# Two transformer layers with routed experts on one core: separate staging of keys and queries, full double buffers for raw weights and activations, rows turned inside the first expert layer

### What is the reference?

```python
def _L0_attn_ref(x, Wq, bq, Wk, bk, Wv, bv, Wo, bo):   # 16 heads of 8
    q = _rope_headaxis((x @ Wq.T + bq).reshape(b, s, h, d)) / jnp.sqrt(jnp.float32(d))
    k = _rope_headaxis((x @ Wk.T + bk).reshape(b, s, h, d))
    v = (x @ Wv.T + bv).reshape(b, s, h, d)
    ...                                  # keys within 32 positions of a query
    probs = jax.nn.softmax(scores, axis=-1)
    return ctx @ Wo.T + bo
def _L0_ffn_ref(x, router_W, router_b, ln_g, ln_b, W1, b1, W2, b2):
    w, idx = jax.lax.top_k(x @ router_W + router_b, 2)
    ...                                  # h: x normalised, with ln_g and ln_b of the expert
    a = jax.nn.gelu(jnp.einsum('bseh,ehf->bsef', h, W1) + b1, approximate=False)
    y = jnp.einsum('bsef,efh->bseh', a, W2) + b2 + x[:, :, None, :]
    return jnp.einsum('bseh,bse->bsh', y, gates)
def _L1_attn_ref(x, wq, wk_down, wv_down, wk_up, wv_up, wo):  # 8 heads of 128, causal
    ...
def _L1_ffn_ref(hidden_states, gate_w, w1, b1, w2, b2):       # top 1 of 8, relu
    ...
x = L0_attn_x
xn = _layernorm(x, axis=-1)
x = x + _L0_attn_ref(xn, ...) + _L0_ffn_ref(xn, ...)
xn = _layernorm(x, axis=-1)
x = x + _L1_attn_ref(xn, ...) + _L1_ffn_ref(xn, ...)
```

### Which lines change?

In layer 0 keys and queries are staged in two separate places: for pairs 0 and 1 in the tile buffers `trr`, for pairs 2 and 3 in the end of `pt`, which the exponentials also write. In layer 1 they are staged in free parts of the stacks. The raw expert weights get two buffers of a whole expert (both matrices) instead of two of one matrix, and four experts instead of three are split ahead on GpSimd in layer 0. The activation `a` gets two buffers. `turn_rows` of the next tile moves from behind `w1` to between its second and third matmul.

```diff
-EXPERT_STEPS = ({1 + 3 * i: e for i, e in enumerate(range(3, E))}, {1 + 2 * i: e for i, e in enumerate(range(2, E))})
+EXPERT_STEPS = ({2 + 3 * i: e for i, e in enumerate(range(4, E))}, {1 + 2 * i: e for i, e in enumerate(range(2, E))})
...
-        raw2 = sb("raw", [P, 2, FF])
+        raw2 = sb("raw", [P, 2, 2 * FF])
...
-        a, tx, ys, xrow = cut(tr, (1, FF), (2, P), (YSLOT, P), (NSLOT, ROW))
+        a, tx, ys, xrow = cut(tr, (2, FF), (2, P), (YSLOT, P), (NSLOT, ROW))
...
-        staged = aw[:, 2 * PTOK:].rearrange("p (v t) -> p v t", v=2)
-        made = ((staged, staged), (staged, kst[:, KV1:, :], qst[:, H1:H1 + 2, :]))
+        before_tiles = tuple(halves(trr[:, FF + 2 * PTOK * k:FF + 2 * PTOK * (k + 1)]) for k in range(2))
+        in_pt = tuple(halves(pt[:, 3 * 2 * PTOK + 2 * PTOK * k:3 * 2 * PTOK + 2 * PTOK * (k + 1)].bitcast(F32R)) for k in range(2))
+        in_stacks = (qst[:, H1:H1 + 2, :], kst[:, KV1:, :], qst[:, H1 + 2:H1 + 4, :])
+        def made(n, p, k):
+            if n == 1:
+                return in_stacks[k]
+            return (before_tiles if isinstance(p, int) and p <= 1 else in_pt)[k]
...
@@ load_experts (SyncE)
-                    at_least(sp, s.w_lo, 2 * (E * n + e) - 1)
-                    sp.dma_start(raw2[:, 0, :], w1[e]).then_inc(s.w_raw[0], 16)
-                    at_least(sp, s.w_lo, 2 * (E * n + e))
-                    sp.dma_start(raw2[:, 1, :].rearrange("p (c m) -> p c m", c=FC),
-                                 w2[e].rearrange("(c p) m -> p c m", p=P)).then_inc(s.w_raw[1], 16)
+                    if E * n + e >= 2:
+                        sp.wait_ge(s.w_lo, E * n + e - 1)
+                    sp.dma_start(raw2[:, e % 2, 0:FF], w1[e]).then_inc(s.w_raw[e % 2], 16)
+                    sp.dma_start(raw2[:, e % 2, FF:].rearrange("p (c m) -> p c m", c=FC),
+                                 w2[e].rearrange("(c p) m -> p c m", p=P)).then_inc(s.w_raw[e % 2], 16)
...
-                        load_experts(n, (3, 2)[n], (4, 3)[n])
+                        load_experts(n, (4, 2)[n], (6, 4)[n])
...
-                        if it == 0 and i - 1 in EXPERT_STEPS[n] and EXPERT_STEPS[n][i - 1] + 1 < E:
-                            e = EXPERT_STEPS[n][i - 1] + 1
+                        if it == 0 and i - 1 in EXPERT_STEPS[n] and EXPERT_STEPS[n][i - 1] + 2 < E:
+                            e = EXPERT_STEPS[n][i - 1] + 2
...
@@ round_made (ScalarE), layer 0
-                            at_least(act, s.made_out[1 - k], 16 * (p + k))
+                            at_least(act, s.made_out[k], 16 * p)
...
@@ hidden (ScalarE)
-                        act.wait_ge(l.at_done, tile_count(n, it, t))
-                        act.activation(a[:, 0, :], HB[:], func).then_inc(l.gelu_done, 1)
+                        act.wait_ge(l.at_done, buffer_count(n, it, t))
+                        act.activation(a[:, t % 2, :], HB[:], func).then_inc(l.gelu_done, 1)
...
@@ exponentials (ScalarE), layer 0
+                            if tiles and tiles != LAST_TILES[n] and b == 0 and u in (4, 6):
+                                act.wait_ge(s.made_out[(u - 4) // 2], 16 * (it + 2))
...
@@ pair (ScalarE), ahead of its first rows
+                    if tiles and n == 0:
+                        for k in range(2):
+                            act.wait_ge(s.made_out[k], 16 * (it + 1))
...
@@ w1 (TensorE)
                         mm_(HB[:], xh[:, t % 2, :], wt[:, bass.ds(w + FF, FF)], start=False, stop=False)
+                        if t + 1 < tiles:
+                            turn_rows(t + 1)
                         mm_(HB[:], xl[:, t % 2, :], wt[:, bass.ds(w, FF)], start=False, stop=False)
...
                                 weights[t + 1] = weights_at(t + 1)
-                                turn_rows(t + 1)
```

More of the change, by code:

```diff
@@ L219, in build @@
         vt = cnf[:, 0:PTOK]
-        tr = sb("tr", [P, FF + 2 * P + YSLOT * P + NSLOT * ROW])
+        tr = sb("tr", [P, 2 * FF + 2 * P + YSLOT * P + NSLOT * ROW])
         trr = sb("trr", [P, 4 * FF + 4 * P], F32R)
@@ L240, in build @@
         kst, qst = sb("kst", [P, G0, PTOK], F32R), sb("qst", [P, H0, PTOK], F32R)
-        aw = sb("aw", [P, 4 * PTOK], F32R)
+        aw = sb("aw", [P, 6 * P], F32R)
         wq0h, wq0l, wk0h, wk0l, wv0h, wv0l = (aw[:, x * P:(x + 1) * P] for x in range(6))
@@ L249, in build, with halves @@
         rwh, rwl = sb("rwh", [P, P], F32R), sb("rwl", [P, P], F32R)
-        staged = aw[:, 2 * PTOK:].rearrange("p (v t) -> p v t", v=2)
-        made = ((staged, staged), (staged, kst[:, KV1:, :], qst[:, H1:H1 + 2, :]))
+        def halves(t):
+            return t.rearrange("p (v t) -> p v t", v=2)
+        before_tiles = tuple(halves(trr[:, FF + 2 * PTOK * k:FF + 2 * PTOK * (k + 1)]) for k in range(2))
[5 more added lines that the diff above has]
+            return (before_tiles if isinstance(p, int) and p <= 1 else in_pt)[k]
         made_w = (((wk0h, wk0l), (wq0h, wq0l)),
@@ L267, in build @@
         ln = sb("ln", [P, 5, NT])
-        vrow, vcol = sb("vrow", [16, P]), sb("vcol", [P, 16])
+        vrow, vcol = tr[0:16, NT * ROW + P:NT * ROW + 2 * P], sb("vcol", [P, 16])
         V_BQ, V_RB, V_GATE, V_BROT = 0, 3, 4, 12
@@ L460, in _ @@
             sp.dma_start(wvu, d['L1_attn_wv_up']).then_inc(s.w1load, 16)
-            load_experts(0, 0, 1)
+            load_experts(0, 0, 2)
             sp.wait_ge(s.zero, 4)
@@ L485, in store_made @@
                 sp.wait_ge(s.made_lo, MADE_BASE[n] + MADE[n] * it + k + 1)
-                sp.dma_start(to.rearrange("v r t -> r v t"), f32(made[n][k][rows])).then_inc(s.made_out[k], 16)
+                sp.dma_start(to.rearrange("v r t -> r v t"), f32(made(n, it, k)[rows])).then_inc(s.made_out[k], 16)
             def fill_stacks(n, it, b):
@@ L563, in _ @@
             empty_slots(0)
-            load_experts(0, 1, 3)
+            load_experts(0, 2, 4)
             for n in range(2):
@@ L569, in _ @@
                 if n == 0:
-                    load_experts(1, 0, 1)
+                    load_experts(1, 0, 2)
                 for k in range(NSLOT):
@@ L578, in _ @@
                 if n == 0:
-                    load_experts(1, 1, 2)
                     sp.wait_ge(s.zero, 16)
@@ L591, in _ @@
         def _(pool):
-            pool.memset(vrow[:], 0.0).then_inc(s.zero, 1)
+            pool.memset(vrow, 0.0).then_inc(s.zero, 1)
             pool.memset(rw, 0.0).then_inc(s.zero, 1)
@@ L607, in split_rest @@
                 for e in range(first, end):
[L608 to L611, removed]
+                    pool.wait_ge(s.w_hi, E * n + e + 1)
+                    pool.tensor_tensor(wt1[:, e, 1, :], raw2[:, e % 2, 0:FF], f32(wt1[:, e, 0, :]), ALU.subtract)
+                    pool.tensor_tensor(wt2[:, e, :, 1, :], raw2[:, e % 2, FF:].rearrange("p (c f) -> p c f", c=FC),
                                        f32(wt2[:, e, :, 0, :]), ALU.subtract).then_inc(s.w_lo, 1)
-            split_rest(0, 0, 3)
+            split_rest(0, 0, 4)
             for n in range(2):
@@ L671, in round_experts @@
                 for e in range(first, end):
[L672 to L675, removed]
+                    act.wait_ge(s.w_raw[e % 2], 32 * (4 * n + e // 2 + 1))
+                    act.activation(wt1[:, e, 0, :], raw2[:, e % 2, 0:FF], ACT.Copy)
+                    act.activation(wt2[:, e, :, 0, :], raw2[:, e % 2, FF:].rearrange("p (c f) -> p c f", c=FC), ACT.Copy).then_inc(s.w_hi, 1)
             act.wait_ge(s.vec_ps, 1)
@@ L686, in _ @@
                 act.activation(wqT[:, i * 512:(i + 1) * 512], S[:, i, :], ACT.Copy).then_inc(s.wqT_sb, 1)
-            round_experts(0, 0, 1)
+            round_experts(0, 0, 2)
             act.wait_ge(s.w1_ps, 1)
@@ L690, in _ @@
             act.activation(wf1[:].rearrange("p s c -> p (s c)"), S[:, 2, 256:512], ACT.Copy).then_inc(s.w1_sb, 1)
-            round_experts(0, 1, 2)
             def route_0():
@@ L725, in round_made @@
                     def round_made(p, k):
-                        to = made[n][k][:, 0, :]
+                        to = made(n, p, k)[:, 0, :]
                         act.wait_ge(s.made_ps, MADE_BASE[n] + MADE[n] * p + k + 1)
@@ L787, in pair @@
                         if n == 0:
-                            round_experts(0, 2, 3)
+                            round_experts(0, 2, 4)
                         (route_0, route_1)[n]()
@@ L877, in _ @@
             pe.wait_ge(s.vload, 16 * 5)
-            nc.tensor.transpose(M[:, 0:16], vrow[:], ident[0:16, 0:16]).then_inc(s.vec_ps, 1)
+            nc.tensor.transpose(M[:, 0:16], vrow, ident[0:16, 0:16]).then_inc(s.vec_ps, 1)
             pe.wait_ge(s.vec_sb, 1)
@@ L1083, in turn_hidden @@
                         for c in range(FC):
-                            x_ = nc.tensor.transpose(AT[:, c * P:(c + 1) * P], a[:, 0, c * P:(c + 1) * P], ident)
+                            x_ = nc.tensor.transpose(AT[:, c * P:(c + 1) * P], a[:, t % 2, c * P:(c + 1) * P], ident)
                         x_.then_inc(l.at_done, 1)
```

(8 more changed lines are left out.)

### What does the profiler show before the change?

How to read it: one execution, slowest core, us unless ns; L and a number is a source line. 1 busy time by engine, 2 the same in 40 slices (tenths; PEclk the granted TensorE clock), 3 DMA queues, 4 the chain that set the end, 5 groups by cost and what they waited for, 6 DMA issues and landing times.

```text
span 655.1 us, 11959 instructions
## 1 busy us (share of the span) xinstructions
PE 484.0 (74%) x4093; PEld 373.8 (57%) x4094; DVE 364.3 (56%) x868; ACT 245.3 (37%) x428; POOL 140.2 (21%) x143
## 2 busy tenths in 40 slices
PE   1832874868978688886887988476667997997992
PEld 1621752657756466764665766354445766776762
DVE  7618880147731335662225663968646657756754
ACT  1422213334355614347354434450351450460350
POOL 7113773001211010211110223304500111111110
PEclk9855555989998788999878999985588999998997
DMA  7965595220122030111220005137663152152004
GB/s 213 163 98 161 153 166 103 72 60 22 32 92 65 9 75 5 31 63 51 69 61 12 24 19 167 33 91 175 194 171 69 48 162 61 30 162 71 11 14 138
DMA packets 74299, 55.91 MB, mean 85 GB/s; under 512 B 15085, under 2 KB 65656, under 8 KB 74248
## 3 DMA queue, kind: packets, MB, share of 16 engines
q1 hardware_dynamic: 70728, 47.95, 30.5%
q0 software_dynamic: 3520, 7.27, 3.7%
HBM read 32.98 MB, written 21.87 MB: 84 GB/s over the span
## 4 chain that ended last, share of the span: by engine, by line
PE 46%; DVE 22%; ACT 11%; DMA 9%; issue 8%; SPq 1%; POOL 1%; ACTq 0%; DVEq 0%; POOLq 0%
PE S L820 15%; PE M L820 7%; PE XY L820 6%; DVE vm L1512 3%; PE HB L1074 3%; PE AT L1084 3%; DMA raw<-in_L_ffn_w 2%; DMA kd<-aw 2%; DMA raw<-in_L_ffn_W 2%; PE HB L1075 2%; PE HB L1077 2%; PE HB L1076 2%; ACT pt L770 2%; DVE cn L1512 2%; ACT tr L743 2%
## 5 line engine op out<-in xcount | busy, mean ns | idle before, releaser
L820 PE MATMUL S<-cb 128*128 128x320 bf16 (+2 forms) x448 | 119.0, 318 | 44.7 <-ACT pt L770 16.8
L634 POOL DMA_INDIRECT ytok<-tr x62 | 59.2, 956 | 404.8 <-DVE tr L1535 404.8
L1526 DVE TENSOR_TENSOR trr<-AT,trr 128x512 fp32r<-128x512 f32 x62 | 42.7, 689 | 87.5 <-ACT trr L760 87.5
L820 PE MATMUL S<-kst,qst 96*128 96x160 f32 (+2 forms) x384 | 86.8, 347 | 0.0
L820 PEld LDWEIGHTS S<-cb 128*128 128x128 bf16 x448 | 41.6, 109 | 78.4 <-issue 27.8
L820 PE MATMUL XY<-wt,trr 128*128 x496 | 70.4, 285 | 10.9 <-DVE trr L1522 10.9
L820 PE MATMUL S<-qst,kst 98*128 98x320 f32 (+1 forms) x192 | 76.1, 482 | 0.0
L820 PEld LDWEIGHTS XY<-wt,trr 128*128 128x128 f32 x496 | 62.1, 192 | 19.1 <-issue 19.1
L820 PEld LDWEIGHTS S<-kst,qst 96*128 96x128 f32 x384 | 67.6, 232 | 3.8
L820 PE MATMUL M<-pt,vm 128*32 128x160 f32 (+2 forms) x768 | 48.3, 322 | 13.3 <-DVE cn L1514 6.6
L743 ACT ACTIVATE tr<-XY,gbt 128x128 f32<-128x128 f32 x39 | 17.8, 457 | 100.8 <-PE XY L1067 100.8
(11 more groups left out here) (247 smaller groups left out, 864.1 us busy)
## 6 DMA issues: line engine op xcount, KB each, us to landing
qst<-qd SPq DMA_DIRECT2D x24, 256.0 KB
raw<-in_L_ffn_W SPq DMA_DIRECT2D x16, 256.0 KB, 2.9
raw<-in_L_ffn_w SPq DMA_DIRECT2D x16, 256.0 KB, 2.9
tr<-xbuf SPq DMA_DIRECT2D x62, 65.0 KB, 2.1
kst<-kd SPq DMA_DIRECT2D x24, 128.0 KB
qst<-qd SPq DMA_DIRECT2D x96, 32.0 KB
wt<-ytok SPq DMA_DIRECT2D x12, 256.0 KB, 4.4
xbuf<-trr SPq DMA_DIRECT2D x1, 2496.0 KB, 18.9
```

Source lines behind the costliest of these rows:

```text
L634: pool.indirect_dma_start(ytok[n], bass.IndirectOffsetOnAxis(ap=xrow[:, k, P:P + 1].bitcast(I32), axis=0), ys[:, t % YSLOT, :], None).then ...
L820: return mm_(o, w, x, start=start, stop=stop, skip_group_check=True)
L1526: V.tensor_tensor(al[:, t % 2, :], AT[:], f32(ah[:, t % 2, :]), ALU.subtract).then_inc(l.lo_done, 1)
```

### How fast was the old version?

| | |
|---|---|
| time, median of 3 runs | 654.08 us (653.66 to 658.5) |
| the profiled execution's own time | 656.89 us |
| its span | 655.1 us |
| TensorE matmul busy | 484.0 us (74%) |
| VectorE busy | 364.3 us (56%) |
| ScalarE busy | 245.3 us (37%) |
| GpSimd busy | 140.2 us (21%) |
| chain that ended last | PE 46%, DVE 22%, ACT 11%, DMA 9%, issue 8% |
| mean granted TensorE clock | 0.854 |

### What was predicted before the run?

The prediction took TensorE, at 74% of the span, to bound the kernel, and its idle waits on the path as winnable. Terms of 9, 8, 3 + 4 and 5 us summed to 29: 654 - 29 = 625 us, between 608 and 642.

### Faster or slower?

Run time went down by 8.8%.

The kernel after takes 598.59 us, median of 4 runs (594.25 to 605.28), against 653.87 us (651.57 to 658.5) in the same runs of the kernel before: a ratio of 0.9124, 95% interval 0.9044 to 0.9205. The execution of 605.28 us was a slow one, and every ratio here compares fast executions alone, so it differs a little from the quotient of the medians. The profiled execution took 597.48 us, its span is 595.7 us, the mean granted TensorE clock rose from 0.854 to 0.896.

What follows compares the result with a forecast made beforehand.

Steps and rivals of the forecast that it cites:

- with gelu earlier, part of the 16.8 us for the exponentials: 3 + 4 us: Two activation buffers: TensorE's 4.0 us wait before next first layer goes, part of its exponentials wait; 3 + 4 us.
- The row is now turned two matmuls earlier: 8 us: Layer 0 tiles: the earlier turn covers about 0.4 us of each of 27 waits, 10.9 us together; saves 8 us.
- Queries wait until the keys are stored: 9 us: Layer 0's opening pair: separate staging removes TensorE's 11.8 us wait for the queries' split behind the keys' store; 9 us.
- Two experts load whole: 5 us: Layer 1: loads alternate with rounding and splitting on the chain; of some 16 us of loads, 5 us counted.
- The feared other side: First pair's saving only moves, exponentials wait for stores, turning rows early delays hidden layers: 664 us; slower given 0.03.

### Why was the prediction wrong?

The forecast was faster, 625 us with a range of 608 to 642; the kernel took 598.59 us, so the direction was right and the gain, 55 us, nearly twice the 29 us of the sum. The main cause of the measured outcome is the second activation buffer: put alone into the kernel before, it gave a ratio of 0.947, about 35 us of 654.

**The step that failed: "with gelu earlier, part of the 16.8 us for the exponentials: 3 + 4 us".** This is the term for the second activation buffer: 3 us of TensorE's wait for gelu ahead of the next first layer, and 4 us of its wait for the exponentials. The mechanism was named, and the term was mis-sized: 7 us where 35 to 38 were measured (38 us when, with the rows turned in their old place, the second buffer was taken away). Three things were missed.

- The two waits were cut too little. With the second buffer alone they fell by 11.3 us (16.8 to 8.3 and 4.0 to 1.2).
- Of the 16.8 us 16.0 stand where TensorE and ScalarE wait for each other in a ring: in the second passes of layer 0's pairs 1 and 2, which compute the scores again for the exponentials. Each step there holds gelu, the exponentials, and up to two table loads of 1.28 us between them. Gelu with its load stood idle until the transposes of the tile before were done, and TensorE then waited, up to 3.1 us at a time, for the exponentials behind it. In one second pass ScalarE's idle time ahead of gelu and its load, 11.4 us, fell to 0.1 us, and the pass from 52.30 to 40.51 us; with the buffer alone it took 40.50 us. The sum starts from TensorE's 74% of the span, and no term of it is read from the idle time of ScalarE, busy 37%. The page before shows the wait badly: it lists gelu's group with 37.6 us idle, but only 1.8 us of them lie in these two second passes. The 21.4 us ahead of gelu's table loads, which do lie there, are in a group that the page leaves out as small. Nor is ScalarE's idle time everywhere worth the same: with the buffer alone 23 us of it in the second passes gave 22 us, and 24.5 us in layer 1's tiles gave 6 us.
- A wait of TensorE cost twice. In the two second passes TensorE's idle time fell by 11.1 us together, and the busy time of the same matmuls by another 11.3 us, as the granted clock rose from 0.84 and 0.86 to 1.00 of 2.4 GHz. Behind a wait of 3.10 us in pair 1, first-layer matmuls began up to 0.43 us apart; in the kernel after the distance was 0.24 us where no other matmul lay between. The clock goes with the buffer: it was 0.95 and 0.96 in these passes with the buffer alone, and 0.78 to 0.90 in the two kernels that had all of the change but the second buffer, with the turn early or late. That the waits hold the clock down is read from this; no run changed the one without the other. The Trainium skill ("TensorE: Matmul & The Clock Gate", "HAM oscillation — how this bites in real kernels") describes a kernel whose waits for DMA between bursts of matmuls throttle the array again each time. The trace agrees in kind, with those clocks, though the waits here are for ScalarE. The sum priced waits alone.

On the table loads the Trainium skill ("ScalarE: Activation LUTs", "What ACT_TABLE_LOAD costs") gives about 1283 ns for the load and about 1380 ns more for a drain. The trace agrees with the load (1283 ns in every second pass) and shows no drain: gelu ended at 191.36 us, the load began at 191.37 us and the exponential behind it at 192.66 us, so 1.3 us a switch is the price here.

**"The row is now turned two matmuls earlier: 8 us"**, the term for turning the next tile's rows inside the first expert layer, failed as well. The wait for the split of the turned rows did go, from 10.9 to 0.3 us. But the wait for the gating of an earlier tile (the weighting of its output), which the turn also needs, rose from 5.5 to 10.1 us, another 4.9 us (none before) came as gaps ahead of the scores in which TensorE waited for nothing that the profile shows, and the time from one tile to the next stayed at 4.4 us. With the turn moved back the ratio was 0.911, against 0.9124. The early turn even depends on the second buffer: with one buffer, moving the turn into the layer took the kernel from 0.9697 to 1.0032 of the time before.

**"Queries wait until the keys are stored: 9 us"**, the term for separate staging, was near for pair 0 of layer 0, the one place it named: it fell from 68.4 to 59.1 us, and with one shared buffer put back it took 66.5 us. But kernels with the same staging and raw buffers took 59.1 to 64.7 us there, so 2 to 7 us of it are shown. The term missed the other place where the same wait stands, the opening, up to the first maxima of the scores. There VectorE waited twice ahead of the splits of keys and queries: 7.8 us while ScalarE, whose rounding it needed, waited for an expert's weights, and 5.9 us for the store of the keys. The rest of the routing came behind these splits, and began at 48.9 us, against 38.9 us after the change. With one shared buffer the first maxima came at 68.6 us instead of 60.5, and the ratio was 0.9366, so staging was worth 0.024, or about 16 us (with some 7 us of uncertainty), not 9.

**"Two experts load whole: 5 us"** was near for the stage it named: layer 1's pair 0 fell from 45.6 to 38.4 us, and went back to 45.8 us with raw buffers of one matrix. It missed a part of the opening (first maxima at 64.9 us with small buffers, 60.5 without); in all the small buffers, with one expert less split ahead on GpSimd, cost 0.0175, or 11 us, with some 7 us of uncertainty.

The parts come to 62 us, against the 55 us measured, which their uncertainties would allow. An overlap in the opening is in the traces too: shared staging put back lengthened it by 8.1 us and small raw buffers by 4.4 us, but the kernel with both of them (the one before, with only the second activation buffer added) opened in 68.3 us, 7.8 us more than the kernel after. Why the opening varied by 3 us and pair 0 of layer 0 by 5.6 us between kernels that are alike there stays open.

The feared other side, a saving of the first pair that is lost again behind it, did not come: pair 1 began its tiles at 119.6 us instead of 136.2 us, and the 16.5 us stayed.

### What carries over to other kernels?

Read a change stage by stage: follow the chain in that stretch, and price the change by the idle time of the engines on it and its releasers, however low their share of the whole span is. Look ahead of small groups too, such as table loads: the wait that mattered here, 21.4 us, stood ahead of one with 11.5 us of work. A single buffer between an engine that switches functions and a consumer in another stage of the pipeline made a ring of waits here; a second buffer can be worth more than every reordering around it, and a reordering may need it first. Where a wait keeps TensorE below its full clock, add the slower matmuls behind the wait to the wait itself.

### What was not expected of the hardware?

In layer 0's second passes about half of what the shorter waits gave came from the clock: 412 to 416 matmuls took 38.51 us at a mean granted clock of 0.84 and 32.30 us at 1.00. A ScalarE table load cost 1.28 us, and the activation behind it began 0.01 us after its end. Stores and loads in the opening varied: a 256 KB load of one expert matrix landed in 2.9 us at the median, but one in the opening stood on the chain for 10.34 us and the store of keys in pair 0 for 10.26 us.
